# Four chained attention layers: one of two values products of the last layer in tiles of 32 columns instead of 64

### What is the reference?

```python
end = 77                                        # 77 text, 4 object, 4 other, the rest (171) image tokens
q = heads(x @ to_q_w)                           # 20 heads of 8
h_txt = sdpa(q, heads(ctx[:, :77]   @ to_k_w),        heads(ctx[:, :77]   @ to_v_w))
h_obj = sdpa(q, heads(ctx[:, 77:81] @ to_k_object_w), heads(ctx[:, 77:81] @ to_v_object_w))
h_oth = sdpa(q, heads(ctx[:, 81:85] @ to_k_others_w), heads(ctx[:, 81:85] @ to_v_others_w))
h_ip  = sdpa(q, heads(ctx[:, 85:]   @ to_k_ip_w),     heads(ctx[:, 85:]   @ to_v_ip_w))
out = merge(h_txt + h_obj + h_oth + h_ip) @ to_out_w + to_out_b + x
```

### What does the change do?

Layer 3's second chunk of tokens (128 to 255) holds tokens of the last segment alone, which is 9 of the 36 columns. Those 9 are moved to the second place of the field, so that in this chunk all that is not zero stands in the first 32 columns. The first part of the values product now does the first chunk for all four heads, in 64 columns, two heads beside each other; the second part does the second chunk for all four, in 32 columns each. For the four to have rows of their own in that chunk, two of them are read from 23 columns earlier, so that their results stand 23 rows lower in the 64 rows of their pair; the transposes of layer 3 write these units 23 columns earlier. The counts of matmuls stay: eight a quad. Layers 1 and 2 are as before.

```diff
+def place_of(l, g):
+    return (0, 2, 3, 1)[g] if l == 3 else g
+
+SHIFT = 23
...
-                for c in ([part] if per == 4 else range(KT)):
-                    for i in (range(4) if per == 4 else range(2 * part, 2 * part + 2)):
-                        h, r = 4 * j + i, i % per
-                        ins = mm(bank[4][r * rows:(r + 1) * rows, i // per * S:(i // per + 1) * S],
-                                 buf[:, s % 2, c, h, :], probs[:, (s * H + h) % 8, c, :],
-                                 start=(c == 0), stop=(c == KT - 1))
+                if per == 2:
+                    columns = vals_wide[:, s % 2, part].rearrange("p h k -> p (h k)")
+                    wide = (64, 32)[part]
+                    for i in range(4):
+                        h, shifted = 4 * j + i, i // 2
+                        k = 64 * h + (0, (-SHIFT, 32 - SHIFT)[part])[shifted]
+                        r = 64 * (i % 2) + 32 * part * shifted
+                        ins = mm(bank[4][r:r + wide, shifted * S:(shifted + 1) * S], columns[:, k:k + wide],
+                                 probs[:, (s * H + h) % 8, part, :], start=(part == 0 and not shifted), stop=(part == 1))
+                    if part == 1:
+                        ins.then_inc(o_full, 1)
+                    return
+                for i in range(4):
+                    h = 4 * j + i
+                    ins = mm(bank[4][i * rows:(i + 1) * rows, 0:S], buf[:, s % 2, part, h, :],
+                             probs[:, (s * H + h) % 8, part, :], start=(part == 0), stop=(part == 1))
...
-                        ins = nc.tensor.transpose(out[:, i * P:(i + 1) * P], outT[:, u, qt * P:(qt + 1) * P],
+                        k = i * P - (SHIFT if l == 3 and u % 2 else 0)
+                        ins = nc.tensor.transpose(out[:, k:k + P], outT[:, u, qt * P:(qt + 1) * P],
                                                   ident[:])
...
-                        ins = copy(buf[:, s % 2, c, :, 9 * g:9 * g + D],
+                        k = 9 * place_of(l, g)
+                        ins = copy(buf[:, s % 2, c, :, k:k + D],
```

More of the change, by code:

```diff
@@ L1455, in mark_segments @@
                         for g in range(segs):
-                            ins = ts(vals[pattern][:, :, c, :, 9 * g + D],
+                            k = 9 * place_of(3 if pattern == 2 else 0, g) + D
+                            ins = ts(vals[pattern][:, :, c, :, k],
                                      ones[:, 0:2 * H].rearrange("p (i h) -> p i h", i=2),
```

### What does the profiler show before the change?

One profiled execution on the slowest core, in us unless ns is written; L12 is line 12 of the kernel. 1 busy time (PEld: TensorE's weight loads), 2 busy tenths in 40 slices (PEclk: granted clock), 3 DMA queues, 4 the chain that ended last, 5 costly groups with the idle time before them and its releaser, 6 DMA issues.

```text
span 660.1 us, 12322 instructions
## 1 busy us (share of the span) xinstructions
PE 564.5 (86%) x4116; PEld 374.3 (57%) x4116; DVE 390.2 (59%) x1588; ACT 385.7 (58%) x963; POOL 153.8 (23%) x259
## 2 busy tenths in 40 slices
PE   7276999989999989997977878888898899898885
PEld 4144776667667766765534445455555565564552
DVE  1355555454355445435766899987877877767121
ACT  2114555665567557656655777786656756556561
POOL 6101001100110011013235475751411211202021
PEclk9555899989999999999577899899989999999997
DMA  4967410530261022003105032523523514300000
GB/s 140 229 119 170 107 47 22 126 89 7 57 175 36 8 68 56 8 15 74 36 20 107 11 93 52 106 64 74 127 69 73 131 48 97 75 27 1 26 11 10
DMA packets 61057, 46.43 MB, mean 70 GB/s; under 512 B 4265, under 2 KB 59369, under 8 KB 60997
## 3 DMA queue, kind: packets, MB, share of 16 engines
q1 hardware_dynamic: 58469, 43.62, 28.4%
q10 hardware_dynamic: 2528, 2.04, 1.1%
HBM read 28.03 MB, written 17.61 MB: 69 GB/s over the span
## 4 chain that ended last, share of the span: by engine, by line
PE 62%; DVE 19%; ACT 9%; issue 5%; DMA 3%; POOL 2%; SPq 0%; DVEq 0%; POOLq 0%; ACTq 0%
PE bank L787 21%; PE bank L763 8%; PE bank L795 8%; DVE negmax L1245 7%; PE bank L720 5%; PE bank L816 5%; PE bank L849 4%; PE bank L704 4%; ACT probs L1020 4%; DVE bank L1272 2%; DVE rest L1382 2%; DMA qstack<-q_dram 2%; DVE bank L1260 2%; PE bank L891 1%; ACT qsplit L1000 1%
## 5 line engine op out<-in xcount | busy, mean ns | idle before, releaser
L1245 DVE TENSOR_REDUCE negmax<-bank 128x2 f32<-128x154 f32 (+5 forms) x640 | 202.2, 368 | 26.3 <-PE bank L704 26.0
L1020 ACT ACTIVATE probs<-bank 128x512 f32<-128x512 f32 x280 | 153.8, 596 | 55.6 <-PE bank L720 37.5
L787 PE MATMUL bank<-early_late,probs 128*128 128x269 f32 x640 | 168.6, 406 | 9.8 <-DVE parts_out L1283 9.1
L787 PEld LDWEIGHTS bank<-early_late,probs 128*128 128x128 f32 x640 | 117.3, 193 | 45.5 <-DVE parts_out L1283 17.8
L1053 ACT ACTIVATE bank<-bank 128x256 f32<-128x256 f32 x160 | 59.3, 371 | 72.9 <-PE bank L787 72.2
L720 PE MATMUL bank<-qstack,kstack 54*128 54x256 bf16 (+1 forms) x640 | 65.2, 282 | 35.9 <-ACT probs L1020 14.3
L704 PE MATMUL bank<-kstack,qstack 48*128 48x256 bf16 x640 | 67.2, 287 | 16.4 <-DMA qstack<-q_dram 10.4
L720 PEld LDWEIGHTS bank<-qstack,kstack 54*128 54x128 bf16 (+1 forms) x640 | 20.1, 95 | 87.3 <-ACT probs L1020 44.2
L1565 POOL TENSOR_TENSOR steered<-steered,semk 128x512 f32<-128x512 f32 x40 | 51.4, 1288 | 56.8 <-ACT steered L1000 56.8
L1283 DVE COPY parts_out<-bank 128x13 f32<-128x13 f32 x160 | 24.3, 166 | 68.2 <-ACT bank L1053 67.6
L1543 POOL TENSOR_TENSOR early_late<-vals_wide,colscale 128x26 f32<-128x26 f32 x80 | 17.1, 237 | 203.7 <-PE bank L787 202.8
(11 more groups left out here) (117 smaller groups left out, 684.1 us busy)
## 6 DMA issues: line engine op xcount, KB each, us to landing
kstack<-k_dram SPq DMA_DIRECT2D x32, 240.0 KB
qstack<-q_dram SPq DMA_DIRECT2D x32, 240.0 KB, 4.8
k_dram<-ksplit SPq DMA_DIRECT2D x16, 240.0 KB, 3.6
q_dram<-qsplit SPq DMA_DIRECT2D x16, 240.0 KB, 2.4
k_dram<-ksplit SPq DMA_DIRECT2D x16, 160.0 KB, 2.7
q_dram<-qsplit SPq DMA_DIRECT2D x16, 160.0 KB, 2.0
early_late<-in_text SPq DMA_DIRECT2D x4, 512.0 KB
early_late<-in_text SPq DMA_DIRECT2D x4, 496.0 KB
```

The costliest lines, as they stand in the source:

```text
L787: ins = mm(out[:, 0:E + COLS], probs[:, n % 8, c, qt * P:(qt + 1) * P], text[:, batch(s) % 2, n % RING, c, 0:E + COLS], start=(c == 0), st ...
L1020: nc.scalar.activation(probs[:, n % 8].rearrange("p c q -> p (c q)"), source, ACT.Exp, scale=SCALE).then_inc(probs_ready, 1)
L1245: return nc.vector.tensor_reduce(dst[:, :, g:z], src[:, :, lo:hi].rearrange("p s (g k) -> p s g k", g=z - g), AX.X, ALU.max, negate=True)
```

### How fast was the old version?

| | before |
|---|---|
| time, median of 3 runs | 658.36 us |
| the profiled execution: its time, span | 661.92 us, 660.1 us |
| TensorE (matmul) busy | 564.5 us, 86% |
| VectorE busy | 390.2 us, 59% |
| ScalarE busy | 385.7 us, 58% |
| GpSimd busy | 153.8 us, 23% |
| chain that ended last: TensorE, VectorE, ScalarE | 62%, 19%, 9% |
| line 763, layers 1 and 2 (32 columns), 640 instructions | 48.6 us busy |
| line 763, layer 3 (64 columns), 320 instructions | 38.9 us busy |

### Faster or slower?

Change in run time: -0.83%.

The kernel after takes 654.01 us (median of 17 runs) beside 660.03 us for the kernel before, run beside it (17 runs). The ratio is 0.9917, with a 95% interval of 0.9894 to 0.994: 0.83% faster, which is 5.5 us of 660, between 4.0 and 7.0. The ratio compares the fast runs of each kernel alone, so it is not quite that of the two medians. The forecast was 7.6 us, or 1.2%: the direction was right and the time lies in the range, but the forecast gain lies above the interval, and the 0.83% falls into the class "within 1%", which had the smaller chance (0.29 against 0.66 for more).

What follows compares the result with a forecast made beforehand. Layer 3 was taken as bound by a TensorE-ScalarE loop through the values product. 20 quads at 0.43 us give 8.6 us, less about 1 us for VectorE: 658.4 - 7.6 = 650.8 us, 8 times in 10 between 648.8 and 655.5.

Steps and rivals of the forecast that it cites:

- the values product sets the pace of layer 3: Layer 3's bounding loop passes through TensorE's values product, 1.90 us a quad; 0.9 us of slack exceeds the 0.43 us cut.
- a quad saves 0.43 us: Layer 3's values product: two wide rounds and one narrow take 1.47 us, 0.43 less; over 20 quads 8.6 us.
- changes of width keep matmuls from overlapping and could make the kernel slower: Values product in layer 3: two width switches cost a round each, quad 2.42 us, kernel about 669; slower by over 1%: 0.05.
- VectorE would take back 1 us: Layer 3, where the next slot's maxima run: busy VectorE may sometimes hold up TensorE in shorter quads, costing about 1 us.

### Why was the prediction right in direction and too large in size?

**That the values product sets the pace of layer 3: right.** TensorE's values product of a quad (four heads) was on the chain that ended last, and 0.9 us of slack lay between the exponentials that free a score bank and the end of the product in the quad that was read (0.69 us at the least elsewhere). Each product became 0.294 us shorter, and the distance from one quad's product to the next fell by 0.27 to 0.30 us in all 19 distances. The stretch of layer 3's products went from 98.61 to 92.94 us, by 5.67 us, with the granted clock at full in both, while VectorE, ScalarE and GpSimd were as busy as before within 0.14 us. With the second chunk's tiles made 64 columns wide again, and order, moved columns and shift left as in the change, the stretch was 98.60 us and the kernel's ratio to before 0.9988 (0.994 to 1.0035). So the main cause of the 0.83% is the one round of matmuls that each of the 20 quads saves by having four heads beside each other in the second chunk, 0.432 us, less 0.138 us for the change of tile width that this brings.

**That a quad saves 0.43 us: the step that failed.** The sum took a wide round at 0.475 us, a narrow one at 0.52, so 1.47 us for two wide and one narrow in place of 1.90, and nothing for going from one width to the other. By the same measure, the chain, the product took 1.63 us; from its first weight load to the load behind it, it fell from 1.878 to 1.584 us. A saved round is worth 0.432 us (matmul steps of 0.216 us, two a round). That the sum came to the same 0.43 was luck: both of its rounds are means that hold shares of a product's two ends, 0.04 us in a wide and 0.09 us in a narrow one, and these shares cancel as two wide rounds give way to one narrow. Of the 0.432 us, 0.138 us is given back, nearly all at the change of width inside the product: the next matmul starts 0.31 us after the last wide one's start, where it would have been 0.21, and the step after it is 0.024 us longer too. Three runs put this cost down to the width. With three changes of width in a product, and as many rounds as before the change, it took 2.277 us where 1.878 was the time without any: 0.133 us each in the mean (0.15 to wide tiles, 0.12 to narrow ones), with only two heads loaded at once. With the second wait on the exponentials taken away, the product stayed at 1.584 us and the kernel at the change's time (ratio to before 0.9921 beside 0.9917). With both chunks narrow, so no change of width, it took 1.00 us, which is a round and 0.15 us less. The Trainium skill, "TensorEngine Tiling (Array Packing)", section Tiling Modes, Key Properties, says that changing the tiling mode, and not just the tile, drains TensorE. These traces agree in that matmuls and weight loads hold off at a change between 64 and 32 columns, and they give it a price: 0.12 to 0.15 us, with float32 matmuls 256 columns long.

**That changes of width keep matmuls from overlapping and could make the kernel slower, by 0.475 us at each of two: the right mechanism, over three times too dear.** It was named as the way to a slower kernel, priced at a whole round, and left out of the sum that gave the forecast. A change costs about a third of a round, and there is one new one in a product, since the step from the product to the 128-column scores behind it was a change of width already before (the weight loads stopped there for 0.39 us before and 0.41 after).

**That VectorE would take back 1 us: wrong.** VectorE's busy share rose from 51% to 54% as the stretch shrank, but TensorE's waits for VectorE of any length were those of before (1.3 us for the divided sums and 0.9 us for the split maxima). For a score bank that VectorE's maxima had yet to free it waited once, which put the scores off by 0.2 us and the next product not at all. The two errors have opposite signs, and that they partly cancel is luck: 20 x 0.432 = 8.6 us, less 20 x 0.138 = 2.8 us, gives 5.9 us; the stretch gave 5.67 and the timed ratio 5.5 us (4.0 to 7.0). The forecast of 7.6 us lies above that interval.

**How far the one-for-one holds.** With both chunks narrow the product shrank by 0.88 us a quad, 17.6 us in all, and the kernel gained 8.9 us (4.8 to 13.0), the traced stretch 9.2. Of some 8.3 us that this trace lost, 3.4 went at full clock, most of it (2.2) where TensorE waited three times for VectorE's maxima and once long for GpSimd's sums, and 5.0 in the three distances between products that a granted clock of half touched. A small cut came through nearly whole, a large one by half. One execution shows this split, and whether the shorter products brought the clock down stays open.

### What carries over to other kernels?

Count a packed product in rounds of matmuls that run beside each other, take a round's worth from the steady distance of their starts (0.216 us a step here) and not from a mean that has ends in it, and then add a price for each change of tile width in TensorE's order: 0.12 to 0.15 us here, a third of a round. Here narrow tiles among wide ones paid where they saved a whole round at one change, and lost 0.40 us a product where they saved none at three; so tiles of one width should stand together. A cut on the pacing engine comes through as far as the slack of the others reaches. That slack is read ahead as the time between their release and the start that it allows, for every engine that TensorE waits for and at every quad: here 0.29 us a quad fitted, 0.88 us did not.

### What did the runs show of the hardware that was not expected?

A change between 64- and 32-column tiles stops the weight loads for 0.39 to 0.41 us, and costs 0.12 us on the way to narrow tiles and 0.15 us on the way to wide ones. The step across the change is 0.10 us longer either way; the rest is in the step behind it.

The granted clock of TensorE fell to 0.50, so from 2.4 to 1.2 GHz, inside the stretch of layer 3's values products in three of the six profiled kernels, for 3.4 us at a time or twice that. In the 5 us ahead of each of the four drops TensorE's longest idle stretch was 0.8 to 1.5 us. In the kernel with one wait the drop stood at 576 us, just behind an idle stretch of TensorE of 0.91 us, and a product's matmuls were busy for 2.99 us instead of 1.65; the change itself has the same idle time before the same product (0.91 us before 575.37 us) and kept its clock. What tips it was not found.
